# Expert rows split into fp16 pairs in SBUF and transposed by DMA instead of by TensorE, in a mixture-of-experts layer on one Trainium2 core

### What is the reference?

```python
def ffn(x, w_g, c_fc, c_proj):                 # x is layer-normalised, [N, 256]
    top_logits, top_idx = top_k(x @ w_g.T, 2)
    router_probs = softmax(top_logits)
    rank, valid = place_in_expert(top_idx)     # capacity of each expert is limited
    buf = zeros(E, capacity, C).at[top_idx, rank].add(x * valid)
    h = einsum('ecd,edf->ecf', buf, c_fc)      # first layer
    h = square(relu(h))
    expert_out = einsum('ecf,efd->ecd', h, c_proj)   # second layer
    return sum(expert_out[top_idx, rank] * router_probs * valid)
out = x1 + tanh(g_ffn) * ffn(layernorm(x1), ...)
```

### What does the change do?

The rows are split while they still lie with rows on partitions: ScalarE writes the fp16 high part and VectorE the rest into a new SBUF tile `xe_hl`. Two transposing transfers for each tile, issued from the sync queue, write `xe_T` from it, each 128 partitions by 512 fp16 values (128 KB). TensorE's `turn` and its PSUM tile are gone. The split of the next tile moves from behind chunk 2 to behind chunk 0, on both engines. Gathers and splits of tiles beyond the last are left out.

```diff
--- before.py
+++ after.py
@@ -1219,19 +1219,20 @@
     p_st = sb("p_st", [P, RING, SUB])
     rows_in = sb("rows_in", [P, 2, SUB, DX])
     p_two = sb("p_two", [P, SUB, 2])
+    x_hl = sb("xe_hl", [P, 2, SUB, 2, D], F16)
     xT = sb("xe_T", [P, 2, 2, DC, MT], F16)
     r_sb = sb("r_sb", [P, 2, 2 * MT])
     sq_sb = sb("sq_sb", [P, 2, 2 * MT])
     h_hl = sb("h_hl", [P, HR, 2, 2 * MT], F16)
     y_sb = sb("y_sb", [P, 2, SUB, D])
-    ps_x = ctx.enter_context(nc.psum_tensor("pe_x", [P, 2, DC, MT], F32))
     ps_h = ctx.enter_context(nc.psum_tensor("pe_h", [P, 2, 2 * MT], F32))
     ps_y = ctx.enter_context(nc.psum_tensor("pe_y", [P, 2, SUB, 512], F32))
 
     staged, pool_turn = sem("staged"), sem("pool_turn")
     p_mul, p_done = sem("p_mul"), sem("p_done")
     g_in = [sem(f"g_in{i}") for i in range(2)]
-    xe_ps, xe_hi, xe_lo = sem("xe_ps"), sem("xe_hi"), sem("xe_lo")
+    xe_hi, xe_lo = sem("xe_hi"), sem("xe_lo")
+    xt_in = [sem(f"xt_in{i}") for i in range(2)]
     h_ps, relu_done, sq_done, h_hi, h_lo, g2_done = sem("h_ps"), sem("relu_done"), sem("sq_done"), sem("h_hi"), sem("h_lo"), sem("g2_done")
     ye_ps, ye_sb, y_out = sem("ye_ps"), sem("ye_sb"), sem("y_out")
 
@@ -1248,6 +1249,19 @@
 
     @block.sync
     def _(sp):
+        def turn(t, b):
+            sp.wait_ge(xe_hi, t + 1)
+            sp.wait_ge(xe_lo, t + 1)
+            if given(t, 2):
+                sp.wait_ge(h_ps, NCH * (t - 1))
+            for s in range(SUB):
+                sp.dma_start_transpose(xT[:, b].rearrange("p h c n -> p (h c) n")[:, :, s * P:(s + 1) * P],
+                                       x_hl[:, b, s].rearrange("p h d -> p (h d)")).then_inc(xt_in[b], 16)
+
+        for t in range(NT):
+            turn(t, t % 2)
+        for b in range(2):
+            sp.wait_ge(xt_in[b], 16 * SUB * ((NT + 1 - b) // 2))
         sp.wait_ge(w_in, 16 * E)
 
     @block.gpsimd
@@ -1256,7 +1270,8 @@
 
             pool.wait_ge(staged, t + 1)
             if given(t, 2):
-                pool.wait_ge(xe_ps, t - 1)
+                pool.wait_ge(xe_hi, t - 1)
+                pool.wait_ge(xe_lo, t - 1)
                 pool.wait_ge(p_done, t - 1)
             pool.sem_inc(pool_turn, 1)
             for s in range(SUB):
@@ -1274,7 +1289,8 @@
                                         y_sb[:, b, s], None, compute_op=ALU.add).then_inc(y_out, 16)
 
         def step(t, b, q):
-            gather(t + 2, b, (q + 2) % RING)
+            if t + 2 < NT:
+                gather(t + 2, b, (q + 2) % RING)
             if given(t, 1):
                 scatter(t - 1, 1 - b, (q - 1) % RING)
 
@@ -1284,15 +1300,15 @@
         scatter(NT - 1, (NT - 1) % 2, (NT - 1) % RING)
         pool.wait_ge(y_out, 16 * SUB * NT)
         for b in range(2):
-            pool.wait_ge(g_in[b], 16 * SUB * ((NT + 3 - b) // 2))
+            pool.wait_ge(g_in[b], 16 * SUB * ((NT + 1 - b) // 2))
 
     @block.scalar
     def _(act):
         def x_hi(t, b):
-            act.wait_ge(xe_ps, t + 1)
+            act.wait_ge(g_in[b], 16 * SUB * (t // 2 + 1))
             if given(t, 2):
-                act.wait_ge(h_ps, NCH * (t - 1))
-            act.activation(xT[:, b, 0], ps_x[:, b], ACT.Copy).then_inc(xe_hi, 1)
+                act.wait_ge(xt_in[b], 16 * SUB * (t // 2))
+            act.activation(x_hl[:, b, :, 0], rows_in[:, b, :, 0:D], ACT.Copy).then_inc(xe_hi, 1)
 
         def evac(t, b, q):
             if given(t, 2):
@@ -1318,7 +1334,7 @@
                 if given(n, HR):
                     act.wait_ge(g2_done, n - HR + 1)
                 act.activation(h_hl[:, c % HR, 0], r_sb[:, c % 2], ACT.Square).then_inc(h_hi, 1)
-                if c == 2:
+                if c == 0 and t + 1 < NT:
                     x_hi(t + 1, 1 - b)
 
         x_hi(0, 0)
@@ -1327,16 +1343,6 @@
 
     @block.tensor
     def _(pe):
-        def turn(t, b):
-
-            pe.wait_ge(g_in[b], 16 * (t + 2 - b) if not isinstance(t, int) else 16 * SUB * (t // 2 + 1))
-            if given(t, 2):
-                pe.wait_ge(xe_lo, t - 1)
-            for c in range(DC):
-                for s in range(SUB):
-                    i = pe.transpose(ps_x[:, b, c, s * P:(s + 1) * P], rows_in[:, b, s, c * P:(c + 1) * P], ident)
-            i.then_inc(xe_ps, 1)
-
         def weights(v, hl, at, n):
 
             return w_sb[:, bass.ds(v, 1), hl, at:at + n].rearrange("p a n -> p (a n)")
@@ -1344,8 +1350,7 @@
         def first_layer(t, b, c, v):
             n = NCH * t + c
             if c == 0:
-                pe.wait_ge(xe_hi, t + 1)
-                pe.wait_ge(xe_lo, t + 1)
+                pe.wait_ge(xt_in[b], 16 * SUB * (t // 2 + 1))
             if given(n, 2):
                 pe.wait_ge(relu_done, n - 1)
             for half in range(2):
@@ -1379,14 +1384,11 @@
         def run(t, b, v, v_before):
             for c in range(NCH):
                 first_layer(t, b, c, v)
-                if c == 1:
-                    turn(t + 1, 1 - b)
                 if c >= LAG:
                     second_layer(t, b, c - LAG, v)
                 elif given(t, 1):
                     second_layer(t - 1, 1 - b, NCH + c - LAG, v_before)
 
-        turn(0, 0)
         pe.wait_ge(w_in, 16 * E)
         v = None
         for t in range(NT):
@@ -1409,7 +1411,9 @@
 
         def x_lo(t, b):
             dve.wait_ge(xe_hi, t + 1)
-            dve.tensor_tensor(xT[:, b, 1], ps_x[:, b], xT[:, b, 0], ALU.subtract).then_inc(xe_lo, 1)
+            if given(t, 2):
+                dve.wait_ge(xt_in[b], 16 * SUB * (t // 2))
+            dve.tensor_tensor(x_hl[:, b, :, 1], rows_in[:, b, :, 0:D], x_hl[:, b, :, 0], ALU.subtract).then_inc(xe_lo, 1)
 
         def step(t, b, q):
             for c in range(NCH):
@@ -1419,13 +1423,14 @@
                 dve.wait_ge(sq_done, n + 1)
                 dve.wait_ge(h_hi, n + 1)
                 dve.tensor_tensor(h_hl[:, c % HR, 1], sq_sb[:, c % 2], h_hl[:, c % HR, 0], ALU.subtract).then_inc(h_lo, 1)
-                if c == 2:
-                    x_lo(t + 1, 1 - b)
-                    scale_rows(t + 1, 1 - b, (q + 1) % RING)
                 if c == 0:
-                    if given(t, 2):
-                        dve.wait_ge(y_out, 16 * SUB * (t - 1))
-                    stage(t + 2, (q + 2) % RING)
+                    if t + 1 < NT:
+                        x_lo(t + 1, 1 - b)
+                        scale_rows(t + 1, 1 - b, (q + 1) % RING)
+                    if t + 2 < NT:
+                        if given(t, 2):
+                            dve.wait_ge(y_out, 16 * SUB * (t - 1))
+                        stage(t + 2, (q + 2) % RING)
 
         stage(0, 0)
         stage(1, 1)
```

### What does the profiler show before the change?

One profiled execution on the slowest core, in us unless ns is written; L12 is line 12 of the kernel. 1 busy time (PEld: TensorE's weight loads), 2 busy tenths in 40 slices (PEclk: granted clock), 3 DMA queues, 4 the chain that ended last, 5 costly groups with the idle time before them and its releaser, 6 DMA issues.

```text
span 1515.3 us, 44266 instructions
## 1 busy us (share of the span) xinstructions
PE 1373.4 (91%) x15839; PEld 1128.0 (74%) x15839; DVE 1080.1 (71%) x2320; ACT 921.0 (61%) x1687; POOL 719.2 (47%) x747
## 2 busy tenths in 40 slices
PE   4789889898989898658899999999999999999996
PEld 2567667676767667512798989989898989998995
DVE  5788989898989899799555555565656565656553
ACT  3677676777777775648455555555555555555553
POOL 3455555545555553300445454545555554545454
PEclk9998999999999998955899999999999999999998
DMA  4234444444444433393233333333323233333332
GB/s 163 85 115 133 125 127 120 126 123 124 127 119 127 123 96 99 118 321 130 48 48 53 50 52 52 52 52 52 51 49 54 49 53 48 54 48 53 51 53 43
DMA packets 101282, 135.15 MB, mean 89 GB/s; under 512 B 19200, under 2 KB 79776, under 8 KB 100064
## 3 DMA queue, kind: packets, MB, share of 16 engines
q1 hardware_dynamic: 73632, 93.44, 20.1%
q0 software_dynamic: 27456, 38.96, 16.2%
HBM read 72.84 MB, written 53.23 MB: 83 GB/s over the span
## 4 chain that ended last, share of the span: by engine, by line
PE 51%; issue 0%; DMA 0%; POOL 0%; ACT 0%; DVE 0%; POOLq 0%
PE pe_h L1355 25%; PE pe_y L1369 25%; PE pe_x L1337 2%; DMA rows_in<-xn_rows,idx_st 0%; POOL out_rows L1273 0%; DVE xe_T L1412 0%; ACT xe_T L1295 0%; ACT y_sb L1306 0%; POOL rows_in L1263 0%; DVE idx_st L1402 0%; POOLq L1272 0%
## 5 line engine op out<-in xcount | busy, mean ns | idle before, releaser
L1355 PE MATMUL pe_h<-xe_T,we_sb 128*128 128x256 f16 x3408 | 419.8, 273 | 1.6 <-DVE xe_T L1412 1.6
L1369 PE MATMUL pe_y<-we_sb,h_hl 128*128 x3408 | 418.1, 273 | 0.0
L1418 DVE TENSOR_TENSOR sq_sb<-r_sb 128x512 f32<-128x512 f32 x284 | 196.0, 690 | 309.0 <-ACT r_sb L1316 309.0
L1355 PEld LDWEIGHTS pe_h<-xe_T,we_sb 128*128 x3408 | 334.1, 98 | 41.3 <-issue 2.0
L1369 PEld LDWEIGHTS pe_y<-we_sb,h_hl 128*128 128x128 f16 x3408 | 333.5, 98 | 37.8
L1263 POOL DMA_INDIRECT rows_in<-xn_rows,idx_st x146 | 147.2, 1008 | 413.0 <-DVE idx_st L1402 335.2
L1273 POOL DMA_INDIRECT out_rows<-y_sb,idx_st x142 | 256.4, 1806 | 46.7 <-issue 43.1
L1316 ACT ACTIVATE r_sb<-pe_h 128x512 f32<-128x512 f32 x284 | 167.8, 591 | 147.5 <-PE pe_h L1355 147.5
L1421 DVE TENSOR_TENSOR h_hl<-sq_sb,h_hl 128x512 f16<-128x512 f32 x284 | 196.7, 693 | 11.0
L1320 ACT ACTIVATE h_hl<-r_sb 128x512 f16<-128x512 f32 x284 | 179.1, 631 | 9.1
L1306 ACT ACTIVATE y_sb<-pe_y,p_st 128x256 f32<-128x256 f32 x142 | 67.2, 474 | 186.7 <-PE pe_y L1369 177.6
(11 more groups left out here) (161 smaller groups left out, 2030.4 us busy)
## 6 DMA issues: line engine op xcount, KB each, us to landing
wp_raw<-in_w SPq DMA_DIRECT2D x64, 256.0 KB, 4.3
w_split<-wp_s SPq DMA_DIRECT2D x64, 256.0 KB, 3.4
we_sb<-w_split SPq DMA_DIRECT2D x8, 2048.0 KB, 15.0
xg<-in_x SPq DMA_DIRECT2D x16, 512.0 KB, 4.4
cg<-in_ctxT SPq DMA_DIRECT2D x16, 512.0 KB, 4.7
out_rows<-x SPq DMA_DIRECT2D x64, 128.0 KB, 2.4
xn_rows<-xn SPq DMA_DIRECT2D x64, 128.0 KB, 1.7
vw<-vw SPq DMA_DIRECT2D x32, 192.0 KB, 2.8
```

Source lines behind the costliest of these rows:

```text
L1355: i = pe.matmul(ps_h[:, c % 2, half * MT:(half + 1) * MT], weights(v, w, ci * F + f * P, P), xT[:, b, a, ci], start=(ci == 0 and w == 0 an ...
L1369: i = pe.matmul(ps_y[:, b, s, 0:D], h_hl[:, c % HR, a, half * MT + s * P:half * MT + (s + 1) * P], weights(v, w, at, D), start=(c == 0 and ...
L1418: dve.tensor_tensor(sq_sb[:, c % 2], r_sb[:, c % 2], r_sb[:, c % 2], ALU.mult).then_inc(sq_done, 1)
```

### How long did it take before?

| | before |
|---|---|
| time, median of 3 runs | 1516.93 us (1515.18 to 1517.37) |
| the profiled execution's own time | 1517.11 us |
| its span in the profile | 1515.3 us |
| mean granted clock of TensorE | 0.944 of full speed |
| TensorE matmul busy | 1373.4 us (91% of the span) |
| VectorE, ScalarE, GpSimd busy | 1080.1, 921.0, 719.2 us |
| TensorE busy from 1000 to 1200 us | 200.00 of 200 us, clock 1.00 |
| DMA share and rate from 1000 to 1200 us | 0.32, 51 GB/s |

### Faster or slower?

Faster: a run takes 1.7% less time than it did.

| | before | after |
|---|---|---|
| time, median | 1516.06 us (4 runs, 1514.52 to 1517.37) | 1489.8 us (4 runs, 1487.78 to 1492.53) |
| ratio, 95% interval | | 0.9828 (0.9806 to 0.985) |
| span of the profiled execution | 1515.3 us | 1486.1 us |
| mean granted clock of TensorE | 0.944 | 0.944 |
| first gather of the experts to the end of the span | 796.4 us | 769.3 us |

The change makes the kernel 26 us faster. The last line of the table is 718.93 to 1515.3 us before and 716.85 to 1486.1 us after: 27.1 of the 29.2 us between the two spans lie in the experts' stage. The other 2.1 us lie ahead of it, where no instruction was changed, and are not counted as the change's.

A forecast was written before the change was run, and what follows sets the result against it. The prediction took TensorE's matmul chain to bound the experts' stage: 1517 us, less 32 for 72 transpose gaps, plus 3 for a later start, gives 1488 us, if the transfers fit their window; range 1482 to 1600 us.

The forecast's parts named there:

- TensorE stays full without the transposes: Experts' stage: with the transposes gone, matmul blocks of 1.31 us follow each other without idle time, so removed gaps count fully.
- 72 gaps of 0.44 us: Experts' stage: one transpose gap between matmul blocks per tile disappears from TensorE's chain, 32 us in all.
- the first tile loses 3 us: Start of the experts' stage: the first matmuls wait for a transfer rather than four transposes, put at 3 us.
- a window of about 6.2 us: Each tile: split pair ready near 1111.3, next tile's first matmul at 1117.5; the two transfers must fit in about 6.2 us.
- a chance of 0.40 stood on slower: Whole kernel: chance given to the change making it slower by over 0.2%; faster by over 0.2% had 0.54.
- the way to the other side: Each tile: transfers cost 8.2 us a pair, tile 12.5 us instead of 10.91, near 1630 us; slower by over 0.2%: 0.40.

### Why was the prediction right?

The main cause of the measured outcome: in the experts' stage TensorE's matmuls were the whole chain, and the four fp32 transposes of a tile stood in it for 0.44 us. Taking them out gives 71 x 0.436 = 31.0 us; a later start of the stage (2.6 us) and short waits at three tiles (1.2 us) take some of it back. With the transposes and their semaphore waits put back on TensorE, and nothing else changed, the kernel went from 1489.8 to 1519.72 us, above the 1516.06 us of before.

- That TensorE stays full without the transposes: it held. The step between blocks of 12 matmuls is 1.31 us everywhere in a middle tile after, where one step a tile was 1.75 us before. From 800 to 1400 us TensorE is busy for 599.9 of 600 us. The forecast counted 72 gaps of 0.44 us, 32 us; 71 stood between blocks, as the first tile's transposes lie ahead of the first block.
- That the first tile loses 3 us by waiting for a transfer: it lost 2.6 us. The 3 us were set without a row of such a transfer. The prediction did not have the second tile, which waits 0.82 us more, nor two later ones that start 0.23 and 0.14 us late. Without any transfer, the rows left unturned, the kernel took 1485.31 us, so all the transfers together cost 4.5 us.
- That the split, moved behind chunk 0 (the first of a tile's four chunks), leaves a window of about 6.2 us: it is 6.3 us, from VectorE's end at 1108.14 to the next tile's matmul at 1114.44. Whether a pair of transposing transfers fits into it no row of the kernel before could say: the nearest were a plain store (1.7 us) and a scatter (4.1 us), and a chance of 0.40 stood on slower. In the trace of the changed kernel the pair has landed 4.7 us after VectorE's end in the middle, 3.8 us at best and 6.4 us at worst. So the margin is 1.6 us at the middle tile and nothing at two; that the pair fitted was a judgement that came out, and closely. With each pair issued twice the window was exceeded, and the kernel took 1599.26 us. With the split put back behind chunk 2, where the window is under 1 us, it took 1868.48 us. So the change pays only with the move of the split that came with it.
- The step that failed is in the way to the other side. It took the two transfers one behind the other, at 4.1 us each, and counted a missed window by its waits alone, 1.6 us a tile for 1630 us. In the trace the second transfer is issued while the first is under way, so a pair costs an issue of 1.2 to 2.4 us and one landing, 2.4 to 5.1 us from the second issue. And a missed window costs more than its waits: with the split put back behind chunk 2, 3.4 us of wait a tile brought another 2.0 us a tile (139.9 us in all) of busy time, by estimate 1.8 of it slower matmuls.

The Trainium skill says in "DMA: Bandwidth & Descriptors", section "Rules for kernel authors", to issue a DMA early, do compute, and wait on its semaphore late, so that its fixed cost overlaps. By that rule the place of the split decides, and the runs agree: the same transfers cost 4.5 us in all when issued behind chunk 0 and 378.7 us more when issued behind chunk 2.

The time itself, 1489.8 us beside 1488 forecast, is near because the gap and its count lie in the rows and the start was put about right; that nothing was added at each tile depended on the window.

### What carries over to other kernels?

Where one engine's instructions are the chain without a break, work moved from it to DMA engines that have room (here 0.32 busy before) is worth its full time, less a longer start, provided the new latency ends inside the window between the data being ready and their use; so read that window off the timeline first, and move the producer earlier together with the transfer. Set the slowest transfer against the window and not the middle one (here 6.4 and 4.7 us against 6.3). A window missed by a microsecond or more was paid at every tile, and twice: 1.25 us of wait a tile cost 87.0 us and 25.4 us of longer TensorE work, and 3.4 us a tile cost 238.6 and 139.9 us.

### What did the runs show of the hardware?

- A transposing transfer of 128 x 512 fp16 values (128 KB) from SBUF to SBUF holds the sync queue for 1.27 us (median of 142; 1.19 to 2.48), so a queue of them issues about one in 1.3 us. The DMA view of the kernel with the split behind chunk 2 gives 3.0 us from issue to landing:

```profile
xe_T<-xe_hl SPq DMA_TRANSPOSE x138, 3.0
```

- The Trainium skill says in "Advanced Engine Details and Errata", section "X-Bar Transpose (TRN2)", that transposing DMAs are as fast as regular ones. The rows here differ for the landing of one transfer: plain stores of 128 KB from SBUF to HBM in the same program landed in 1.7 us, the transposing ones in 3.0 us; what is compared is the landing of single transfers, with other targets and other company, so the comparison is rough and does not settle how they compare in bandwidth.
- The transposing transfers move their bytes in packets of 241 bytes on average (18.11 MB in 75072 packets) and take 13.0% of the DMA engines' time, where gathers and scatters take 32.4% for twice the bytes (37.57 MB in 26976 packets).
- After a wait of 3.5 us in the kernel with the split behind chunk 2 TensorE's clock was at its lower level: blocks of 12 matmuls took 2.74 and 2.56 us (the level of 1.2 GHz) before they were back at 1.31 us (2.4 GHz). At the tile before, after a wait of 3.6 us, the first block still took 1.62 us and the second 2.56 us. After a wait of 2.4 us in the kernel with each pair issued twice the first block took 2.37 us, but after one of 2.1 us at the tile before it 1.50 us.
